# z cut between the halves of the fourth pick, low halves behind the block sums' opening additions, the last two row tiles sized together

## Chip, cores and metric

One core of a Trainium2 chip. The metric is the device time of one execution in microseconds, the median of three runs. The engines are PE (matmul), DVE, ACT, POOL and SP (which only issues transfers); each works through its own program in order and waits on semaphores.

## What is computed

Two layers over 2048 tokens of 512 numbers, each with the input added and a normalisation of each row behind it:

```python
delta = h @ gate_w.T - local_point
approx = up @ local_approx_output.T            # up = h @ up_w.T
for idx in range(6):                           # terms of a series in |delta|
    approx += (exp(log(abs(delta)) * (idx + 1) - discount[idx]) * sign_or_1 * up * keep_or_1) @ fuse_weight[:, :, idx].T
h1 = layernorm(h + approx + silu(h @ ffn_gate_w.T) * (h @ ffn_up_w.T) @ ffn_down_w.T)

inter = h1 @ c1_w.T @ c2_w.T                   # 16 numbers ("z") between, 1792 out
idx = argmax of each block of 32 of inter      # 56 blocks
out = layernorm(h1 + relu(h1 . w1[idx]) @ w2t[idx])
```

## The kernel before

The 2048 tokens are four groups of four tiles of 128 rows. A fp32 product is made of three fp16 products, of high and low halves: `x_hi*w_hi + x_hi*w_lo + x_lo*w_hi`. So whatever PE multiplies has to be split first: ACT writes the high half, POOL or DVE subtracts it for the low half.

**Stages.** The series of the first layer runs until about 116 us. Phase 1 (20 units, five per group, two halves j each) makes the first layer's wide part: gate product into bank `pa`, up product into `pb` (L522), SiLU on ACT (L1005), product on DVE (`swiglu`, L1576), high half on ACT (L1009), low half on POOL (`low`, L1123), and PE's down product (`down`, L542) one unit later. Phase 2 (28 units, seven per group, from 427 us) makes the second layer: all 1792 columns of `h1 @ w1.T` by `seven_products` (L776), a masked Relu that keeps the chosen column of each block, and the product with `w2t` (`second2`, L542, at the end `second_tile`, L865).

**z and the picks.** For each of 16 tiles PE makes z (`z_product`, L670) inside the gate product of the next unit; DVE cuts it in three bf16 pieces (`cut_z`, five small instructions, L1681 to L1689), SP transposes them (`turn_z`, L420), and PE makes four strips of 448 scores of it (`scores`, L685), alternately in the banks `pick_a` and `pick_b`. For each strip DVE runs `pick`: block maximum (L1699), hits (L1701), ranks (L1703), winners (L1705). After the fourth pick of a tile SP turns the winners. In a unit of phase 1 (`unit1` in the vector block) DVE's order is: cut of z, first product, low half of the next tile's rows (L1668), picks 0 to 2, second product, pick 3.

**Block sums.** `seven_products` uses seven block products where eight would be due, and so needs sums of blocks of the weights and of the rows. They are made by POOL in 15 jobs (`SUM_JOBS`): opening additions of high and low halves (L1172, L1174 for weights, L1177 for rows), four further additions, each waiting for the one before (L1180 to L1186, or L1188 to L1194), then ACT makes the high half of the result (`sums_high`, L1057 and L1058, or L1060) and POOL the low one (`lower_quad`, L1201 and L1202, or L1204). Six jobs lie in units of phase 1 (`JOB_IN_SWIGLU`: units 9, 12, 14, 17, 18, 19), nine in units of phase 2 (`JOB_IN_SPARSE`: units 0, 2, 3, 4, 5, 10, 12, 17, 19), where job and lowering are a unit apart.

**A unit of phase 2.** POOL: pair addition (`add_products`, L1211), lowering of the job of the unit before, a job's additions (`raise_quad`), two low halves. DVE: `mask_hidden`, which waits for the pair addition: L1834, L1841, L1844, L1846. ACT: three copies out of the banks (`take_products`: L1081, L1085, L1089), the high half of a block sum, then four Relus (L1104, L1106, twice), which wait for DVE's masks. PE waits for L1081 of a unit before it goes on with `pa` in it (`p1_taken`), and for the low halves of the unit before at the second product (`act_lo`):

```python
pe.wait_ge(p1_taken, n + 1)
if n:
    block_product(pa[:, lower], w_block(0, 1), x_block(1, 0))
```

**The end.** For the last four row tiles DVE adds the product (`take`, L1257), makes mean and variance (`moments`) and the factor 1/sqrt of the variance by shifts and refinement (`size_rows`, eleven instructions, L1642 to L1662; ten for tile 3): tiles 0 and 1 together, tile 2, then tile 3, whose product comes in two halves (L1881). ACT scales tiles 0 to 2 (L1114), DVE tile 3 (L1887), and SP stores the four tiles in order (L512).

Of the kernel before, what the change touches and what calls it, by code (L numbers as in the profile page):

```python
# [28 lines left out]
ALU = mybir.AluOpType  # L29
# [10 lines left out]
TPG = GT // P  # L40
# [75 lines left out]
def program(nc, x, x_t, ug_t, point, discount, fuse_t, w1_all, c1_t, c2_rep, w2_all, consts, out):  # L116
    ctx = ExitStack()
    with ctx:
# [218 lines left out]
        rows_sized, last_row_out = sem("rows_sized"), sem("last_row_out")  # L337

# [552 lines left out]
        def _(act):  # L891
# [219 lines left out]
            for t in range(TPG - 1):  # L1111
                tile = (GROUPS - 1) * TPG + t
                act.wait_ge(rows_sized, max(t, 1))
                act.activation(rows[:, tile, :], rows[:, tile, :], ACT.Identity, bias=row_shift[:, t:t + 1],  # L1114
                               scale=y[:, t:t + 1]).then_inc(rows_out, 1)


        @block.gpsimd
        def _(pool):
# [30 lines left out]
            def raise_quad(i):  # L1150
# [20 lines left out]
                if kind == "w":  # L1171
                    step(nc.gpsimd.tensor_tensor(quad[:, BLK:3 * BLK], *pairs[0], ALU.add))  # L1172
                    for b, at_block in enumerate((0, 3)):
                        step(nc.gpsimd.tensor_tensor(blocks[at_block], *[half[:, b * BLK:(b + 1) * BLK] for half in pairs[1]], ALU.add))  # L1174
                else:
                    for h in range(2):
                        step(nc.gpsimd.tensor_tensor(quad[:, h * 2 * BLK:(h + 1) * 2 * BLK], *pairs[h], ALU.add))  # L1177
                settle()
# [34 lines left out]
            for u in range(1, GROUPS * U1):  # L1213
                low(u, 0, u * 2)
                if u in JOB_IN_SWIGLU:
                    raise_quad(JOB_IN_SWIGLU[u])
                    lower_quad(JOB_IN_SWIGLU[u])
                low(u, 1, u * 2 + 1)
            for n in range(GROUPS * U2):
                g, u = n // U2, n % U2  # L1220
                add_products(n)
                if n - 1 in JOB_IN_SPARSE:
                    lower_quad(JOB_IN_SPARSE[n - 1])
                if n in JOB_IN_SPARSE:
                    raise_quad(JOB_IN_SPARSE[n])
                for j in range(2):
                    m = N1 + n * 2 + j
                    if g == GROUPS - 1 and u >= LATE:
                        pool.wait_ge(act_hi, m + 1)
                        nc.gpsimd.tensor_tensor(late_part(u, j, 1), act32[j], late_part(u, j, 0), ALU.subtract).then_inc(act_lo, 1)  # L1230
                    else:
                        low(GROUPS * U1 + n, j, m)


        @block.vector
        def _(dve):
# [427 lines left out]

            CUBE = 3.0 / 8.0
# [25 lines left out]
            def pick(tile, k, src):  # L1691
# [5 lines left out]
                r = rank[b].rearrange("p (b j) -> p b j", j=SPARSITY)  # L1697
# [3 lines left out]
                v.tensor_tensor(h, s, block_max[b].unsqueeze(2).broadcast_to([P, PB, SPARSITY]), ALU.is_equal).then_inc(score_used, 1)  # L1701
                dve.wait_ge(score_used, PICKS + q + 1)
# [3 lines left out]
                if k == PICKS - 1:  # L1706
                    last.then_inc(winner_ready, 1)
                else:
                    step(last)

# [62 lines left out]
            def unit1(g, u, tile, nxt=None):  # L1773

                cut_z(tile, pick_a)
# [7 lines left out]
                if nxt is not None:  # L1783
                    pick(tile, 3, pick_b)
# [87 lines left out]
            for t in range(TPG - 1):  # L1872
                take(3, sparse_ready, hid_out, [t])
                moments(3, 2, [t])
                if t:
                    size_rows((0, t)[t > 1], t + 1, rows_sized)
            last_row = rows[:, GROUPS * TPG - 1, :]
            for h, bank in enumerate(last_halves):
# [4 lines left out]
                step(v.bn_stats(stats[:, TPG - 2 + h, :], r))  # L1883
            settle()
            step(v.bn_aggr(mv[:, TPG - 1, :], small[:, (TPG - 2) * 6:TPG * 6]))
            size_rows(TPG - 1, TPG)
# [68 lines left out]
```

## Time and profile before

| | us |
|---|---|
| median of three runs (lowest, highest) | 722.35 (721.75, 722.4) |
| the profiled execution | 722.09 |
| its span | 720.3 |
| PE busy | 706.0 |
| DVE, POOL, ACT busy | 527.8, 293.3, 267.3 |
| PE's waits behind the first 120 us | 3.3 |

The span runs from the first to the last instruction of the core; the execution's own time is 1.8 us longer. The granted clock of PE is at its full level in all forty slices of the page. PE's waits of the last row are those for z, for low halves and for the copy L1081.

### The profile page before, as it was taken

To read this page: it belongs to the slowest core of one execution; us is meant where nothing else is said; L and a number is where in the kernel's file an instruction comes from. 1 tells how busy PE (TensorE), PEld (TensorE's weight loads), DVE (VectorE), ACT (ScalarE), POOL (GpSimd) and SP (SyncE) were. 2 spreads that over 40 slices of the span, in tenths; PEclk is the share of its full clock that TensorE was granted. 3 is DMA by queue.
4 is the path that set the end of the run, shared out by engine and by line. 5 is a ranking of instruction groups with operands and counts; after the bars stand their busy time and mean duration, and the time that the engine had idled before them with its cause. 6 is when DMAs were issued, how large, how long until landed. Compare 5 with 4: busy or idle time off the path is not lost.

```text
span 720.3 us, 10333 instructions
## 1 busy us (share of the span) xinstructions
PE 706.0 (98%) x3961; PEld 382.3 (53%) x3961; DVE 527.8 (73%) x983; ACT 267.3 (37%) x450; POOL 293.3 (41%) x278
## 2 busy tenths in 40 slices
PE   7999999999999999999999999999999999999996
PEld 2444444444444444444444456666666666667763
DVE  5979897796787778677787878948885778337236
ACT  1565457444812121221222224444334333443341
POOL 0452452211111161244215666897366435742330
PEclk9999999999999999999999999999999999999999
DMA  9637309401000110110000221122222101210101
GB/s 326 257 113 223 59 3 354 111 3 56 2 15 17 22 21 2 28 27 19 6 15 19 50 49 50 32 61 16 50 72 66 47 3 59 62 45 1 59 2 58
DMA packets 40833, 44.67 MB, mean 62 GB/s; under 512 B 25296, under 2 KB 33104, under 8 KB 39888
## 3 DMA queue, kind: packets, MB, share of 16 engines
q1 hardware_dynamic: 37808, 39.29, 17.8%
q0 software_dynamic: 2112, 4.19, 3.4%
q8 instruction: 31, 0.51, 0.3%
q10 hardware_dynamic: 864, 0.53, 0.2%
q14 instruction: 18, 0.15, 0.1%
HBM read 34.33 MB, written 4.42 MB: 54 GB/s over the span
## 4 chain that ended last, share of the span: by engine, by line
PE 73%; DVE 7%; POOL 5%; issue 2%; ACT 1%; DMA 0%; POOLq 0%; DVEq 0%; ACTq 0%
PE acc L542 27%; PE pb L522 14%; PE pa L522 13%; PE pb L776 7%; PE pa L776 6%; PE acc L619 2%; PE acc L865 1%; DVE big L1703 1%; POOL work L1123 1%; PE pick_a L685 1%; PE pick_b L685 1%; POOL quad L1177 1%; DVE small L1592 1%; POOL big L1130 1%; DVE big L1701 1%
## 5 line engine op out<-in xcount | busy, mean ns | idle before, releaser
L542 PE MATMUL acc<-big,work 128*128 128x512 f16 x1038 | 235.1, 379 | 1.5 <-POOL work L1123 1.5
L1123 POOL TENSOR_TENSOR work<-work 128x512 f16<-128x512 f32 x92 | 110.4, 1212 | 274.7 <-ACT work L1009 214.7
L542 PEld LDWEIGHTS acc<-big,work 128*128 128x128 f16 x1038 | 101.4, 98 | 117.4 <-POOL work L1123 2.0
L522 PE MATMUL pa<-xs,big 128*128 128x512 f16 x480 | 111.2, 379 | 0.0
L522 PE MATMUL pb<-xs,big 128*128 128x512 f16 x480 | 110.1, 379 | 0.0
L1834 DVE TENSOR_TENSOR pa<-pa,big 128x512 f32<-128x512 f32 x28 | 19.6, 699 | 83.3 <-ACT big L1089 69.0
L522 PEld LDWEIGHTS pa<-xs,big 128*128 128x128 f16 x480 | 46.1, 98 | 54.0
L522 PEld LDWEIGHTS pb<-xs,big 128*128 128x128 f16 x480 | 46.1, 98 | 53.3
L619 PE MATMUL acc<-big 128*128 128x512 f16 x336 | 73.9, 379 | 0.3 <-DVE big L1439 0.2
L1009 ACT ACTIVATE work<-work 128x512 f16<-128x512 f32 x40 | 25.2, 630 | 111.5 <-DVE work L1576 111.5
L1130 POOL TENSOR_TENSOR big<-work,big 128x512 f16<-128x512 f32 x27 | 37.0, 1387 | 65.6 <-ACT big L947 65.3
L1104 ACT ACTIVATE work<-work 128x512 f16<-128x512 f32 x52 | 32.3, 622 | 80.1 <-DVE work L1846 57.6
L776 PE MATMUL pb<-big 128*128 128x256 f16 x432 | 56.3, 273 | 0.0
L619 PEld LDWEIGHTS acc<-big 128*128 128x128 f16 x336 | 32.7, 98 | 40.3 <-POOL big L1130 1.2
L1005 ACT ACTIVATE work<-pa,sc 128x512 f32<-128x512 f32 x40 | 27.4, 684 | 62.1 <-PE pa L522 60.0
L1576 DVE SCALAR_TENSOR_TENSOR work<-pb,sc,work 128x512 f32<-128x512 f32 x40 | 29.8, 746 | 24.6 <-PE pb L522 24.5
L776 PE MATMUL pa<-xs,big 128*128 128x256 f16 x336 | 45.7, 273 | 0.4 <-ACT big L1081 0.4
L776 PEld LDWEIGHTS pb<-big 128*128 128x128 f16 x432 | 42.3, 98 | 4.9
L1705 DVE TENSOR_REDUCE big<-big 128x14 f16<-128x448 f16 x64 | 39.7, 620 | 2.2
L1703 DVE TENSOR_TENSOR big<-big,rev_wide 128x448 f16<-128x448 f16 x64 | 38.5, 601 | 2.2
L776 PEld LDWEIGHTS pa<-xs,big 128*128 128x128 f16 x336 | 32.4, 98 | 9.8 <-ACT big L1081 1.0
L1211 POOL TENSOR_TENSOR big<-big 128x256 f32<-128x256 f32 x28 | 20.8, 744 | 39.6 <-ACT big L1085 39.6
(219 smaller groups left out, 984.5 us busy)
## 6 DMA issues: line engine op xcount, KB each, us to landing
big<-in_w_all SPq DMA_DIRECT2D x2, 3840.0 KB, 17.0
big<-in_x_t SPq DMA_DIRECT2D x16, 256.0 KB, 8.6
rows<-in_x POOLq DMA_DIRECT2D x4, 1024.0 KB, 12.7
big<-spread_rows SPq DMA_DIRECT2D x16, 256.0 KB, 6.0
big<-in_w_all SPq DMA_DIRECT2D x2, 1536.0 KB, 11.3
big<-spread_rows SPq DMA_DIRECT2D x16, 192.0 KB, 4.9
out<-rows SPq DMA_DIRECT2D x3, 1024.0 KB, 4.4
big<-in_w_all SPq DMA_DIRECT2D x1, 2048.0 KB, 14.5
```

The lines of the kernel that those rows point to most:

```text
L522: mm = nc.tensor.matmul(dst[:, :], weights(wp)(kc * P, P), x_part16(g, xp, kc), start=(kc == 0 and wp == xp), stop=(kc == KC - 1 and wp == 1))
L542: mm = nc.tensor.matmul(acc[t][:, :], act_part(pair, j, ap, t * P, P), weights(wp)(0, H), start=(first and ap == wp), stop=(last and ap == 1))
L619: mm = nc.tensor.matmul(acc[t][:, :], term_part(m, tp, t * P, P), fuse_part(m, fp), start=(m == 0 and tp == fp), stop=(m == G and tp == 1))
L776: mm = nc.tensor.matmul(dst, weights(k, wp), moving(k, xp), start=(first and k == 0 and wp == xp), skip_group_check=True, stop=(k == KH - ...
L1005: act.activation(act32[j], pa[:, :], ACT.Silu, scale=gate_out[:, bass.ds(g, 1)]).then_inc(silu_ready, 1)
L1009: act.activation(act_part(pair, j, 0), act32[j], ACT.Copy).then_inc(act_hi, 1)
L1104: act.activation(late_part(u, j, 0) if late else act_part(GROUPS * U1 + unit, j, 0), act32[j], ACT.Relu, scale=HID_SCALE)
L1123: nc.gpsimd.tensor_tensor(act_part(pair, j, 1), act32[j], act_part(pair, j, 0), ALU.subtract).then_inc(act_lo, 1)
L1130: nc.gpsimd.tensor_tensor(term_part(m, 1), term[n % RING], term_part(m, 0), ALU.subtract).then_inc(term_lo, 1)
L1576: v.scalar_tensor_tensor(out=act32[j], in0=pb[:, :], scalar=up_out[:, bass.ds(g, 1)], in1=act32[j], op0=ALU.mult, op1=ALU.mult).then_inc(s ...
L1703: step(v.tensor_tensor(r, h, rev_wide[:, :].rearrange("p (b j) -> p b j", j=SPARSITY), ALU.mult))
L1705: last = v.tensor_reduce(winner[:, bass.ds((tile % 2) * P + k * PB, PB)], r, axis=AX.X, op=ALU.max)
```

## The change

1. `pick` becomes `find_hits` and `rank_hits`. In the fourth pick of a phase 1 unit that holds a job (9, 12, 14, 17, 18), the cut of the next tile's z goes between them, and the next unit's own cut is left out.
2. `raise_quad` becomes `merge_halves` (opening additions) and `raise_quad` (the four others). In phase 2 the unit's two low halves go between them; in phase 1 the order stays.
3. Tiles 2 and 3 are sized together once tile 3's moments are there: DVE writes variance plus eps, ACT takes Sqrt of the two columns, DVE takes the reciprocal and one refinement. ACT calls Sqrt once ahead, before it waits for the first sizing. ACT scales tile 2 behind this.

```diff
-            for t in range(TPG - 1):
+            def scale_row(t):
...
+            act.activation(c1_inv, disc_sb[:, 0:1], ACT.Sqrt, scale=0.0)
+            act.wait_ge(rows_sized, 1)
+            scale_row(0)
+            scale_row(1)
+            act.wait_ge(ve_ready, 1)
+            act.activation(ya[:, 2:TPG], ve[:, 2:TPG], ACT.Sqrt).then_inc(root_ready, 1)
+            act.wait_ge(rows_sized, 2)
+            scale_row(2)
...
                 if n in JOB_IN_SPARSE:
-                    raise_quad(JOB_IN_SPARSE[n])
+                    merge_halves(JOB_IN_SPARSE[n])
                 for j in range(2):
...
                         low(GROUPS * U1 + n, j, m)
+                if n in JOB_IN_SPARSE:
+                    raise_quad(JOB_IN_SPARSE[n])
...
+            def size_last_rows(t0, t1, scaled):
+
+                at = slice(t0, t1)
+                ve_, y_, ya_, half = ve[:, at], y[:, at], ya[:, at], spare[:, at]
+                settle()
+                v.tensor_scalar(ve_, mv[:, at, 1], EPS, None, ALU.add).then_inc(ve_ready, 1)
+                step(v.tensor_scalar(half, mv[:, at, 1], EPS, -0.5, ALU.add, ALU.mult))
+                dve.wait_ge(root_ready, 1)
+                step(v.reciprocal(y_, ya_))
+                settle()
+                step(v.tensor_tensor(ya_, y_, y_, ALU.mult))
+                settle()
+                step(v.tensor_tensor(ya_, ya_, half, ALU.mult))
+                settle()
+                step(v.scalar_tensor_tensor(out=y_, in0=ya_, scalar=1.5, in1=y_, op0=ALU.add, op1=ALU.mult))
+                settle()
+                v.scalar_tensor_tensor(out=row_shift[:, at], in0=mv[:, at, 0], scalar=-1.0, in1=y_,
+                                       op0=ALU.mult, op1=ALU.mult).then_inc(scaled, 1)
...
-                cut_z(tile, pick_a)
+                if g * U1 + u - 1 not in JOB_IN_SWIGLU or u == 2:
+                    cut_z(tile, pick_a)
                 swiglu(g, u, 0)
...
                 if nxt is not None:
-                    pick(tile, 3, pick_b)
+                    find_hits(tile, 3, pick_b)
+                    if g * U1 + u in JOB_IN_SWIGLU and g * U1 + u < GROUPS * U1 - 1:
+                        cut_z(nxt, pick_a)
+                    rank_hits(tile, 3)
...
-            for t in range(TPG - 1):
+            for t in range(2):
                 take(3, sparse_ready, hid_out, [t])
                 moments(3, 2, [t])
-                if t:
-                    size_rows((0, t)[t > 1], t + 1, rows_sized)
+            size_rows(0, 2, rows_sized)
+            take(3, sparse_ready, hid_out, [2])
+            moments(3, 2, [2])
...
-            size_rows(TPG - 1, TPG)
+            size_last_rows(2, TPG, rows_sized)
```

How the order moves, at three places (line, operation, out<-in, shape; `big` holds most of the working tensors, `pick_a` and `pick_b` are the banks of z and scores, `quad` the block sum in the making).

DVE, phase 1, between the second product of unit 17 and the first of unit 18, before:

```order
L1576 SCALAR_TENSOR_TENSOR work<-pb,sc,work 128x512
L1699 TENSOR_REDUCE big<-pick_b 128x14
L1701 TENSOR_TENSOR big<-pick_b,big 128x448
L1703 TENSOR_TENSOR big<-big,rev_wide 128x448
L1705 TENSOR_REDUCE big<-big 128x14
L1681 TENSOR_REDUCE big<-pick_a 128x16
L1683 CAST big<-big 128x48
L1685 TENSOR_TENSOR big<-big 128x16
L1687 CAST big<-big 128x48
L1689 TENSOR_TENSOR big<-big 128x32
L1576 SCALAR_TENSOR_TENSOR work<-pb,sc,work 128x512
```

and now:

```order
L1593 SCALAR_TENSOR_TENSOR work<-pb,sc,work 128x512
L1734 TENSOR_REDUCE big<-pick_b 128x14
L1736 TENSOR_TENSOR big<-pick_b,big 128x448
L1717 TENSOR_REDUCE big<-pick_a 128x16
L1719 CAST big<-big 128x48
L1721 TENSOR_TENSOR big<-big 128x16
L1723 CAST big<-big 128x48
L1725 TENSOR_TENSOR big<-big 128x32
L1745 TENSOR_TENSOR big<-big,rev_wide 128x448
L1747 TENSOR_REDUCE big<-big 128x14
L1593 SCALAR_TENSOR_TENSOR work<-pb,sc,work 128x512
```

The five instructions of the cut (128x16 to 128x32) moved ahead of the rank and the winners.

POOL, phase 2, unit 4 with a job of the rows, from the lowering of unit 3's job to the pair addition of unit 5, before:

```order
L1202 TENSOR_TENSOR big<-quad,big 128x768
L1177 TENSOR_TENSOR quad<-xs 128x512 x2
L1188 TENSOR_TENSOR quad<-quad 128x256
L1190 TENSOR_TENSOR quad<-quad 128x256
L1192 TENSOR_TENSOR quad<-quad 128x256
L1194 TENSOR_TENSOR quad<-quad 128x256
L1123 TENSOR_TENSOR work<-work 128x512 x2
L1211 TENSOR_TENSOR big<-big 128x256
L1204 TENSOR_TENSOR big<-quad,big 128x1024
```

and now:

```order
L1216 TENSOR_TENSOR big<-quad,big 128x768
L1187 TENSOR_TENSOR quad<-xs 128x512 x2
L1133 TENSOR_TENSOR work<-work 128x512 x2
L1202 TENSOR_TENSOR quad<-quad 128x256
L1204 TENSOR_TENSOR quad<-quad 128x256
L1206 TENSOR_TENSOR quad<-quad 128x256
L1208 TENSOR_TENSOR quad<-quad 128x256
L1225 TENSOR_TENSOR big<-big 128x256
L1218 TENSOR_TENSOR big<-quad,big 128x1024
```

The two low halves (`work<-work`) went from behind the four further additions to ahead of them; between the last of these and the lowering only the pair addition is left.

ACT at the end, behind the last Relu of phase 2; before it was one row, `rows<-rows,sc,small` three times. Now:

```order
L1107 ACTIVATE work<-work 128x512
L1118 ACT_TABLE_LOAD
L1118 ACTIVATE sc<-disc_sb 128x1
L1115 ACTIVATE rows<-rows,sc,small 128x512 x2
L1123 ACTIVATE small<-small 128x2
L1115 ACTIVATE rows<-rows,sc,small 128x512
```

One load of an activation table comes ahead of the three scalings, the Sqrt of two columns ahead of the third.

## Rows read from the trace of the kernel before

**Rows 1.** The page, part 1: busy us (share of span) and instructions per engine

```profile
PE 706.0 (98%) x3961; PEld 382.3 (53%) x3961; DVE 527.8 (73%) x983; ACT 267.3 (37%) x450; POOL 293.3 (41%) x278
```

**Rows 2.** Waits of PE: us in total, times, longest

```profile
PE acc L542 <- POOL work L1123: 1.5, 2, 0.8
...
PE pick_a L685 <- DMA big<-big: 1.4, 1, 1.4
```

**Rows 3.** Timeline 395 to 403: start us, us, engine, line, op [idle before]

```profile
395.86 0.62 DVE L1701 TENSOR_TENSOR big<-pick_b,big 128x448 f16<-128x448 f32 x1
...
398.01 0.18 DVE L1681 TENSOR_REDUCE big<-pick_a 128x16 f32<-128x32 f32 x1
...
399.13 1.12 SPq L420 DMA_TRANSPOSE big<-big  x1
...
402.26 0.36 PE L685 MATMUL pick_a<-c_stack,big 128*128 128x448 bf16 x1 [1.37 <-DMA big<-big]
...
402.66 0.62 DVE L1699 TENSOR_REDUCE big<-pick_a 128x14 f32<-128x448 f32 x1 [0.45 <-PE pick_a L685]
```

**Rows 4.** Timeline of POOL, 430 to 496, phase 2, units 0 to 6

```profile
433.95 0.73 POOL L1180 TENSOR_TENSOR quad<-quad 128x256 f32<-128x256 f32 x1
...
437.07 2.27 POOL L1123 TENSOR_TENSOR work<-work 128x512 f16<-128x512 f32 x2
...
453.37 0.73 POOL L1180 TENSOR_TENSOR quad<-quad 128x256 f32<-128x256 f32 x1
...
456.96 2.41 POOL L1123 TENSOR_TENSOR work<-work 128x512 f16<-128x512 f32 x2
...
462.15 0.67 POOL L1201 TENSOR_TENSOR big<-quad,big 128x256 f16<-128x256 f32 x1 [1.41 <-ACT big L1058]
...
472.59 0.73 POOL L1211 TENSOR_TENSOR big<-big 128x256 f32<-128x256 f32 x1
...
483.82 0.72 POOL L1211 TENSOR_TENSOR big<-big 128x256 f32<-128x256 f32 x1
...
494.84 0.72 POOL L1211 TENSOR_TENSOR big<-big 128x256 f32<-128x256 f32 x1
```

**Rows 5.** Timeline of ACT, 435 to 501

```profile
436.53 0.61 ACT L1106 ACTIVATE work<-work 128x512 f32<-128x512 f32 x1
...
455.61 0.61 ACT L1106 ACTIVATE work<-work 128x512 f32<-128x512 f32 x1
...
481.67 1.06 ACT L1060 ACTIVATE big<-quad 128x1024 f16<-128x1024 f32 x1 [0.52 <-POOL quad L1194]
...
500.72 0.37 ACT L1081 ACTIVATE big<-pa 128x256 f32<-128x256 f32 x1
```

**Rows 6.** Timeline of DVE at 441 and of PE at 501

```profile
441.23 0.70 DVE L1834 TENSOR_TENSOR pa<-pa,big 128x512 f32<-128x512 f32 x1 [2.25 <-ACT big L1089]
...
501.45 0.81 PE L776 MATMUL pa<-xs,big 128*128 128x256 f16 x6
```

**Rows 7.** Timeline of the end, 712 to 718

```profile
712.19 1.47 PE L865 MATMUL pick_b<-big 128*128 128x256 f16 x12
...
713.54 0.81 ACT L1114 ACTIVATE rows<-rows,sc,small 128x512 f32<-128x512 f32 x1 [2.07 <-DVE sc L1662]
...
714.28 0.47 DVE L1881 SCALAR_TENSOR_TENSOR rows<-pick_b,sc,rows 128x256 f32<-128x256 f32 x1
...
715.49 0.15 DVE L1642 TENSOR_SCALAR small<-small 128x1 f32<-128x1 f32 x1
...
717.28 0.55 DVE L1887 TENSOR_SCALAR rows<-rows,small 128x512 f32<-128x512 f32 x1
...
717.86 0.33 SPq L512 DMA_DIRECT2D out<-rows  x1
```

**Rows 8.** DMA issues of output rows: count, KB each, median us to landing

```profile
out<-rows SPq DMA_DIRECT2D x3, 1024.0 KB, 4.4
...
out<-rows SPq DMA_DIRECT2D x4, 256.0 KB, 2.0
```

More of the change, by code:

```diff
@@ L337, in program @@
         rows_sized, last_row_out = sem("rows_sized"), sem("last_row_out")
+        ve_ready, root_ready = sem("ve_ready"), sem("root_ready")
         W1_BEFORE = 2
@@ L1110, in _ @@
                     hidden(g, u)
-            for t in range(TPG - 1):
+            def scale_row(t):
                 tile = (GROUPS - 1) * TPG + t
-                act.wait_ge(rows_sized, max(t, 1))
                 act.activation(rows[:, tile, :], rows[:, tile, :], ACT.Identity, bias=row_shift[:, t:t + 1],
                                scale=y[:, t:t + 1]).then_inc(rows_out, 1)
+            act.activation(c1_inv, disc_sb[:, 0:1], ACT.Sqrt, scale=0.0)
[6 more added lines that the diff above has]
+            scale_row(2)
         @block.gpsimd
@@ L1148, in _, with merge_halves @@
             blocks = [quad[:, i * BLK:(i + 1) * BLK] for i in range(4)]
-            def raise_quad(i):
+            def merge_halves(i):
                 kind, at, *k = SUM_JOBS[i]
@@ L1177, in raise_quad @@
                         step(nc.gpsimd.tensor_tensor(quad[:, h * 2 * BLK:(h + 1) * 2 * BLK], *pairs[h], ALU.add))
+            def raise_quad(i):
+                kind = SUM_JOBS[i][0]
                 settle()
@@ L1215, in _ @@
                 if u in JOB_IN_SWIGLU:
+                    merge_halves(JOB_IN_SWIGLU[u])
                     raise_quad(JOB_IN_SWIGLU[u])
@@ L1689, in cut_z, with find_hits @@
                 v.tensor_tensor(pieces(6, 2), wide(z_rest, 2), pieces(3, 2), ALU.subtract).then_inc(z_cut, 1)
-            def pick(tile, k, src):
+            def find_hits(tile, k, src):
                 q = tile * PICKS + k
@@ L1696, in pick @@
                 h = hit[b].rearrange("p (b j) -> p b j", j=SPARSITY)
-                r = rank[b].rearrange("p (b j) -> p b j", j=SPARSITY)
                 dve.wait_ge(score_ready, q + 1)
@@ L1701, in pick, with rank_hits @@
                 v.tensor_tensor(h, s, block_max[b].unsqueeze(2).broadcast_to([P, PB, SPARSITY]), ALU.is_equal).then_inc(score_used, 1)
+            def rank_hits(tile, k):
+                q = tile * PICKS + k
+                b = k % 2
+                h = hit[b].rearrange("p (b j) -> p b j", j=SPARSITY)
+                r = rank[b].rearrange("p (b j) -> p b j", j=SPARSITY)
                 dve.wait_ge(score_used, PICKS + q + 1)
@@ L1709, in pick @@
                     step(last)
+            def pick(tile, k, src):
+                find_hits(tile, k, src)
+                rank_hits(tile, k)
             def w2_low(c0, c1):
@@ L1882, in _ @@
                 dve.wait_ge(banks_added, added(2, GROUPS - 1, TPG - 1) + h)
-                step(v.bn_stats(stats[:, TPG - 2 + h, :], r))
+                step(v.bn_stats(stats[:, h, :], r))
             settle()
-            step(v.bn_aggr(mv[:, TPG - 1, :], small[:, (TPG - 2) * 6:TPG * 6]))
-            size_rows(TPG - 1, TPG)
+            step(v.bn_aggr(mv[:, TPG - 1, :], small[:, 0:2 * 6]))
+            size_last_rows(2, TPG, rows_sized)
             v.tensor_scalar(row(3, TPG - 1), row(3, TPG - 1), mv[:, TPG - 1, 0:1], y[:, TPG - 1:TPG],
```

## The prediction

> **What bounds the kernel now.** The page's first part comes first: PE is busy for 706.0 of 720.3 us [rows 1]. Work on another engine counts only where PE waits for it, or behind PE's last matmul. So PE's waits are read next. Behind the start two kinds are left: two waits, 1.5 us together, of the second product for POOL's low halves (L1123), and one of 1.4 us of the scores for z [rows 2]. Then the timeline around these waits, and the end: PE's last matmul ends at 712.19 + 1.47 = 713.66, and DVE, ACT and SP work on to 720.3 [rows 7]. The three edits aim at these three places.
>
> The timeline of POOL shows a fourth thing, and the forecast hangs on it. In the units 4, 5 and 6 of phase 2 POOL's pair addition (L1211) begins at 472.59, 483.82 and 494.84, 11.23 and 11.02 us apart [rows 4]. Behind each hangs a fixed row of work: DVE's masks, ACT's four Relus, and then, in ACT's program order, the copy L1081 of the next unit, without which PE may not go on with bank pa. From the addition at 494.84 to the end of that copy at 500.72 + 0.37 = 501.09 are 6.25 us, and PE goes on at 501.45, only 0.36 us later [rows 4 to 6]. So PE is already within 0.3 us of a ring through POOL, DVE and ACT: whatever PE wins before unit 7 is waited away there unless the addition of unit 6 comes earlier as well.
>
> **Edit 1, z between the halves of the fourth pick.** No instruction is added; five cuts move ahead of two rank steps. In the unit that waited, the hits end at 395.86 + 0.62 = 396.48, the cut ran from 398.01 to 399.13 (1.12 us), and PE began the scores at 402.26, 3.13 behind the transposition's issue [rows 3]. The cut now ends at 396.5 + 1.12 = 397.6, and z arrives at 400.75 at the latest. PE could have begun at 402.26 - 1.37 = 400.89, so the wait goes: -1.4. What stands behind the cut, two rank steps and the winners that SP turns later, has no reader near; in the four other units PE did not wait for z [rows 2], and I cost the move there at nothing, since DVE's next step waits for PE's up product. If that cover were gone it would cost a few tenths each. DVE itself, though, had waited only 0.45 for PE there [rows 3], and is busy through the rest of phase 1. So DVE and POOL enter phase 2 0 to 0.45 us earlier (I take 0.3), while PE comes 1.4 earlier at most.
>
> **Edit 2, low halves behind the opening additions.** Here POOL's instructions are the same, in another order, in nine units. Before: opening additions, four further additions, low halves. Now the low halves stand in the middle, and they wait for ACT's Relus of the same unit. Three costs follow.
>
> Unit 0: the opening additions end at 433.95, the second Relu at 436.53 + 0.61 = 437.14 [rows 4, 5], now 436.85. POOL stands idle from 433.65 to the first one. The second low half (2.27 / 2 = 1.13) ends at 437.98, and the four additions take 437.07 - 433.95 = 3.12 [rows 4]: 441.1. Only then comes the pair addition of unit 1 (0.72), and DVE's mask, which began at 441.23 [rows 6], begins at 441.85: 0.6 late.
>
> Unit 2: DVE is busy from that mask to the next, so the Relus of unit 2, which ended at 455.61 + 0.61 = 456.22 [rows 5], end 0.6 later, at 456.85; POOL had ended its opening additions at 453.37 [rows 4] and waits over two us. Low half to 457.95, four additions to 461.1, where they ended at 456.96 before [rows 4]. ACT's conversion, some 1.1 [rows 5], lets the lowering begin at 462.3 instead of 462.15 [rows 4]: the slack that stood there is used up.
>
> Units 3 to 5: from the lowering to the addition of unit 4 POOL worked for 472.59 - 462.15 = 10.44 without a stop [rows 4], so that addition comes at 472.75. From here on the conversion no longer lies beside the low halves. It begins when the four additions end and takes 1.06 [rows 5] and two hand-offs; POOL has only the pair addition of 0.72 to do meanwhile [rows 4], and stands for some 0.45 per unit. Addition of unit 5: 472.75 + 11.23 + 0.45 = 484.4; of unit 6: 484.4 + 11.02 + 0.45 = 495.9, or 495.5 if a collision in unit 4 does not come back. I take 495.8, 0.95 late. The low halves themselves are done early (in unit 4 some 2 us sooner), so both waits of L542 vanish: -1.5. But the copy L1081 of unit 7 ends at 495.8 + 6.25 = 502.05, and PE goes on at 502.1 instead of 501.45 [rows 6]. **Edits 1 and 2 together: +0.65**, with the 2.9 us that they take away given back as waits of L776 for L1081 in the units 5, 6 and 7. Bounds: with the addition at 494.84, as before, it is 501.14 - 501.45 = -0.3; with another 0.45 per unit, +1.5. The later four units of the nine lie alone, so one mask comes at most a microsecond late there: nothing.
>
> Of the four additions the rows show two prices: 3.12 in unit 0 and 456.96 - 453.37 = 3.59 in unit 2, where DVE worked beside them [rows 4]. The Trainium skill ("SBUF — State Buffer", section "SBUF: two separate sides") says why such a thing can be: VectorE and GpSimd lock a port pair against each other for whole instructions, a VectorE instruction with two SBUF inputs included. The rows agree in kind; by that rule every collision in the units 3 to 5 adds to the ring, and the sum would be 723.9 (the second rival) instead of 722.5.
>
> **Edit 3, the last two tiles sized together.** One sizing of eleven instructions goes, but it does not stand on the path alone. The second half of tile 3 was taken at 714.28 [rows 7]; without the sizing DVE is free and takes it some 0.15 behind PE's end, at 713.8. From there to the first sizing step were 715.49 - 714.28 = 1.21 [rows 7]: 715.0. That step takes 0.15; then Sqrt on ACT for 2 columns, between 0.15, as such a step on DVE [rows 7], and 0.37, as 256 columns on ACT [rows 5]; I take 0.25 with two hand-offs. The nine steps that sized tile 3 took 717.28 - 715.49 = 1.79, 0.2 each [rows 7]; four (reciprocal to refinement) make 0.8: 716.25. DVE scales tile 3 from 716.3 to 716.85, 1.0 earlier than 717.28 + 0.55 [rows 7]. Tile 2, however, is now scaled after the shift (716.4) and takes ACT 0.81, to 717.25, where it ended at 714.35 before; and SP stores in order, 0.33 per issue [rows 7]. Tile 3's store is issued at 717.3 + 0.33 = 717.6 instead of 717.86: -0.25. A 256 KB store lands after 2.0, one of 1024 KB after 4.4, 0.8 per further 256 KB [rows 8]; two stores 0.33 apart may cost the second up to 0.47. I take **-0.2**; bounds -1.0 (ACT's path hidden) and +0.3. The table load and Sqrt ahead of ACT's wait lie in a pause that ends only with the first sizing, and cost nothing.
>
> **Sum.** 0.65 - 0.2 = +0.45 on the profiled execution's 722.09: 722.54. That execution lies 0.26 under the median of the three runs, 722.35, and within their range; I say 722.5. A change under 0.2% (1.44 us) can hardly be told from none in this kernel.
>
> **Rivals.**
> 1. The ring gets shorter. The collision of unit 2 (0.47) and PE's earlier arrival bring the addition of unit 6 to 494.3; PE keeps 0.3 + 0.5, and the end gives its full 1.0: 720.2. For it: contention differs in each order. Against: the idle times in the units 0 and 2 are certain.
> 2. The ring gets longer, the other side. Three collisions of 0.47 in the units 3 to 5 beside the sum: 722.5 + 1.4 = 723.9. It is slower by over 1.44 from two of them on. For it: rows 4 show one in unit 2. Against: DVE mostly waits while POOL is in its four additions.
> 3. All waits go and nothing takes their place: 722.09 - 1.4 - 1.5 - 0.2 = 719.0. PE would reach unit 7's copy at 501.45 - 2.9 = 498.55, so the addition of unit 6 would have to begin at 492.2, 2.6 sooner than now; no row shows how.
> 4. z is still late (its transposition waits for another transfer), the ring is as before: 721.9.
>
> **How the numbers follow.** Forecast 0.55, rival 1 0.17, rival 2 0.20, rival 3 0.05, rival 4 0.03. Faster: rivals 1 and 3, 0.22; slower: rival 2, 0.20; the same: 0.58. The range 720.2 to 724.0 takes in the bounds of the ring (-0.3 to +1.5) and of the end (-1.0 to +0.3) and both middle rivals; rival 3 and the outer edges are left out.
>
> **What would show it.** Right: no wait of L685 for z; no wait of L542 for L1123; waits of PE in L776 for L1081, over 2 us in all; the pair addition of unit 6 over 22.5 us behind that of unit 4; the third store issued just before the fourth. Wrong: L776 waits under 0.5 us, or a span under 719.5.

## The result, and the profile after

The change makes the kernel slower: 723.74 us (median of 8 runs) against 721.75 (8 runs of the kernel before, the three of the table above among them), a ratio of 1.0029 with a 95% interval of 1.002 to 1.0038. That is 2.0 us. The profiled execution of the changed kernel took 723.64, its span is 721.8 (721.84 in the trace, where that of before is 720.28); PE's last matmul ends at 715.21 instead of 713.66. The two profiled executions are only 1.55 us apart, since that of before (722.09) lies 0.34 above the median of its eight runs. In the experiments below two executions at a lower granted clock (824.92 us in run 1 and 745.64 of the kernel before, clock 0.851 and 0.947) are left out of the medians.

All three waits that the change aims at are gone, and others stand there. PE's waits, the changed kernel (in all, times, longest; the lines of the file have moved, L1082 is L1081 of before, L777 is L776):

```profile
PE pa L777 <- ACT big L1082: 3.2, 6, 1.1
...
PE pb L777 <- DVE work L1897: 0.7, 2, 0.5
PE pick_a L671 <- DVE big L1736: 0.3, 1, 0.3
```

Neither row of [rows 2] is left. The new first row is the copy that the ring through POOL, DVE and ACT releases. The page's first part by itself would mislead here:

```profile
PE 708.3 (98%) x3961; PEld 382.6 (53%) x3961; DVE 530.7 (74%) x969; ACT 268.7 (37%) x453; POOL 291.9 (40%) x278
```

PE is busy 2.3 us more than in [rows 1] with the same number of matmuls. Of this 1.7 lies in the first 100 us (97.28 against 95.60), which the change does not touch.

**z.** Timeline of the unit that had waited, DVE and SP, then PE (start us, us, engine, line, op):

```profile
395.50 0.62 DVE L1736 TENSOR_TENSOR big<-pick_b,big 128x448 f16<-128x448 f32 x1
396.04 0.18 DVE L1717 TENSOR_REDUCE big<-pick_a 128x16 f32<-128x32 f32 x1
...
397.25 0.38 DVE L1745 TENSOR_TENSOR big<-big,rev_wide 128x448 f16<-128x448 f16 x1
...
397.36 1.12 SPq L421 DMA_TRANSPOSE big<-big  x1
...
400.38 0.35 PE L686 MATMUL pick_a<-c_stack,big 128*128 128x448 bf16 x1
```

The cut stands between hits and ranks, its transposition is issued 1.77 us earlier than in [rows 3] (of which 0.36 is this execution's earlier start), and PE goes on without a wait.

**POOL, units 0 to 6 of phase 2**, answering to [rows 4] (L1182 and L1184 are opening additions, L1133 low halves, L1225 the pair addition, L1215 and L1218 the lowering):

```profile
434.30 2.28 POOL L1133 TENSOR_TENSOR work<-work 128x512 f16<-128x512 f32 x2 [2.30 <-ACT work L1107]
...
439.63 0.73 POOL L1225 TENSOR_TENSOR big<-big 128x256 f32<-128x256 f32 x1
...
447.99 0.75 POOL L1225 TENSOR_TENSOR big<-big 128x256 f32<-128x256 f32 x1 [1.07 <-ACT big L1086]
448.69 1.15 POOL L1182 TENSOR_TENSOR quad<-big 128x512 f32<-128x512 f16 x1
449.81 1.29 POOL L1184 TENSOR_TENSOR quad<-big 128x256 f32<-128x256 f16 x2
456.01 2.34 POOL L1133 TENSOR_TENSOR work<-work 128x512 f16<-128x512 f32 x2 [4.91 <-ACT work L1107]
...
462.88 0.67 POOL L1215 TENSOR_TENSOR big<-quad,big 128x256 f16<-128x256 f32 x1 [0.57 <-ACT big L1059]
...
473.32 0.73 POOL L1225 TENSOR_TENSOR big<-big 128x256 f32<-128x256 f32 x1
...
485.06 0.73 POOL L1225 TENSOR_TENSOR big<-big 128x256 f32<-128x256 f32 x1
486.27 2.13 POOL L1218 TENSOR_TENSOR big<-quad,big 128x1024 f16<-128x1024 f32 x1 [0.48 <-ACT big L1061]
...
496.69 0.73 POOL L1225 TENSOR_TENSOR big<-big 128x256 f32<-128x256 f32 x1
```

POOL stands idle for the Relus 2.30 us in unit 0 and 4.91 in unit 2, and 0.48 to 0.58 for ACT's conversion in each unit from 3 on. In unit 3 it had stood 1.41 for that before, in the units 4 to 6 not at all. The pair addition of unit 6, 494.84 before, begins at 496.69. What follows it, ACT and then PE in unit 7:

```profile
502.57 0.36 ACT L1082 ACTIVATE big<-pa 128x256 f32<-128x256 f32 x1
...
502.99 0.83 PE L777 MATMUL pa<-xs,big 128*128 128x256 f16 x6 [0.48 <-ACT big L1082]
```

From the addition to the end of the copy are 6.24 us (6.25 before). PE's 502.99 is 1.54 later than the row of [rows 6], and from unit 8 to the end every unit lies 1.55 later. So the whole loss is made between the first pair addition and unit 7.

**Why the Relus of unit 2 are so late** stands in DVE's timeline of the units 1 and 2 (L1885 the first step of a mask):

```profile
440.39 0.70 DVE L1885 TENSOR_TENSOR pa<-pa,big 128x512 f32<-128x512 f32 x1 [3.76 <-POOL big L1225]
...
447.98 0.16 DVE L1637 SCALAR_TENSOR_TENSOR small<-small 128x4 f32<-128x4 f32 x1
448.17 0.58 DVE L1630 SCALAR_TENSOR_TENSOR small<-small 128x4 f32<-128x4 f32 x1
448.78 1.08 DVE L1632 TENSOR_TENSOR small<-small 128x4 f32<-128x4 f32 x1
449.90 0.59 DVE L1637 SCALAR_TENSOR_TENSOR small<-small 128x4 f32<-128x4 f32 x1
...
451.76 0.68 DVE L1885 TENSOR_TENSOR pa<-pa,big 128x512 f32<-128x512 f32 x1
```

The mask of unit 1 waits for POOL's pair addition: it begins 11.49 us behind the first pair addition, where it was 10.44 before. So the normalisation of rows that DVE does next is about a microsecond later against POOL than before. Its last three small steps, 0.16 us each when nothing stands beside them, take 0.58, 1.08 and 0.59, and each ends when an instruction of POOL does: at 448.75 (pair addition until 448.73), at 449.86 (first opening addition until 449.84) and at 450.49 (the first of the next two until 450.47).

**The end** (PE, DVE, ACT, SP), answering to [rows 7]:

```profile
713.74 1.47 PE L866 MATMUL pick_b<-big 128*128 128x256 f16 x12
...
715.25 0.48 DVE L1933 SCALAR_TENSOR_TENSOR rows<-pick_b,sc,rows 128x256 f32<-128x256 f32 x1 [1.02 <-PE pick_b L866]
...
716.68 0.20 ACT L1123 ACTIVATE small<-small 128x2 f32<-128x2 f32 x1 [3.66 <-DVE small L1687]
...
717.78 0.54 DVE L1939 TENSOR_SCALAR rows<-rows,small 128x512 f32<-128x512 f32 x1
717.90 0.81 ACT L1115 ACTIVATE rows<-rows,sc,small 128x512 f32<-128x512 f32 x1 [1.01 <-DVE sc L1698]
...
718.73 0.33 SPq L513 DMA_DIRECT2D out<-rows  x1
...
719.11 0.43 SPq L513 DMA_DIRECT2D out<-rows  x1
```

From PE's end to the last store's issue are 719.11 - 715.21 = 3.90 instead of 4.20; from the issue to the end of the span 2.73 instead of 2.42. The gain of 0.3 is given back in full, since the two last stores are now 0.38 us apart.

### The profile page after: what moved, and what is told of

It reads as the page before. It is cut to its first block, busy times and chain, and to the rows that moved or that the text cites. A ratio compares the mean times of both kernels' runs of the same rounds, so it can differ in the third digit from the quotient of the medians.

```text
span 721.8 us, 10322 instructions
## 1 busy us (share of the span) xinstructions
PE 708.3 (98%) x3961; PEld 382.6 (53%) x3961; DVE 530.7 (74%) x969; ACT 268.7 (37%) x453; POOL 291.9 (40%) x278
## 4 chain that ended last, share of the span: by engine, by line
PE 69%; DVE 7%; POOL 7%; issue 3%; ACT 2%; DVEq 0%; POOLq 0%; ACTq 0%
PE acc L543 25%; PE pb L523 13%; PE pa L523 13%; PE pb L777 7%; PE pa L777 6%; PE acc L620 2%; PE acc L866 2%; POOL work L1133 2%; DVE big L1745 1%; ACT work L1107 1%; DVE pa L1885 1%; DVE work L1892 1%; PE pick_a L686 1%; DVE big L1736 1%; PE pick_b L686 1%
## 5 line engine op out<-in xcount | busy, mean ns | idle before, releaser
L1133 POOL TENSOR_TENSOR work<-work 128x512 f16<-128x512 f32 x92 | 110.4, 1211 | 292.6 <-ACT work L1010 214.2
L1885 DVE TENSOR_TENSOR pa<-pa,big 128x512 f32<-128x512 f32 x28 | 19.6, 699 | 81.4 <-ACT big L1090 52.9
L777 PE MATMUL pb<-big 128*128 128x256 f16 x432 | 56.3, 273 | 0.7 <-DVE work L1897 0.7
L777 PE MATMUL pa<-xs,big 128*128 128x256 f16 x336 | 45.7, 273 | 3.2 <-ACT big L1082 3.2
L777 PEld LDWEIGHTS pb<-big 128*128 128x128 f16 x432 | 42.1, 98 | 6.1 <-DVE work L1897 1.2
L1745 DVE TENSOR_TENSOR big<-big,rev_wide 128x448 f16<-128x448 f16 x64 | 42.1, 657 | 2.0
L777 PEld LDWEIGHTS pa<-xs,big 128*128 128x128 f16 x336 | 32.1, 98 | 13.4 <-ACT big L1082 4.6
L1107 ACT ACTIVATE work<-work 128x512 f32<-128x512 f32 x56 | 34.3, 613 | 0.0
```

The lines of the kernel that those rows point to most:

```text
L777: mm = nc.tensor.matmul(dst, weights(k, wp), moving(k, xp), start=(first and k == 0 and wp == xp), skip_group_check=True, stop=(k == KH - ...
L1107: act.activation(act32[j], act32[j], ACT.Relu, scale=HID_SCALE).then_inc(act_hi, 1)
L1133: nc.gpsimd.tensor_tensor(act_part(pair, j, 1), act32[j], act_part(pair, j, 0), ALU.subtract).then_inc(act_lo, 1)
L1745: step(v.tensor_tensor(r, h, rev_wide[:, :].rearrange("p (b j) -> p b j", j=SPARSITY), ALU.mult))
```

## The experiments

Three distances, read from each trace, carry the comparison: from the first pair addition to that of unit 4, from that to that of unit 6, and from the first to PE's last end. They don't contain what happens in phase 1, so the z cut shows in the time alone. Times are the median less that of the kernel before in the same job; the interval is that of the ratio. The first two distances are left out where DVE makes the addition of unit 4.

| kernel | first to unit 4 | unit 4 to 6 | first to PE's end | time, us | ratio, 95% |
|---|---|---|---|---|---|
| before | 41.80 | 22.25 | 282.87 | | |
| the change | 44.42 | 23.37 | 286.31 | +1.99 | 1.002 to 1.0038 |
| 1, z alone | 41.80 | 22.23 | 282.84 | -1.70 | 0.9967 to 0.9985 |
| 2, order alone | 44.42 | 23.41 | 286.34 | +3.08 | 1.0029 to 1.0056 |
| 3, z and the end | 41.81 | 22.24 | 282.87 | -1.80 | 0.9968 to 0.9987 |
| 4, new order from unit 3 | 41.78 | 23.39 | 283.68 | -0.83 | 0.9982 to 0.9999 |
| 5, old order in unit 2 | 43.18 | 23.39 | 285.09 | +0.92 | 1.0003 to 1.002 |
| 6, old order in unit 0 | 41.79 | 23.38 | 283.69 | -0.73 | 0.998 to 0.9998 |
| 7, DVE's additions | | | 281.54 | -2.53 | 0.995 to 0.9975 |
| 8, tile 3 first | 41.78 | 22.23 | 282.82 | -1.81 | 0.9964 to 0.9985 |
| 9, sums of unit 2 held | 43.08 | 23.07 | 284.66 | +0.36 | 0.9995 to 1.0013 |
| 10, DVE's addition in unit 1 | 41.77 | 23.09 | 283.37 | -1.09 | 0.9977 to 0.9995 |
| 11, 7 and 8 | | | 281.53 | -2.77 | 0.9945 to 0.9973 |
| 12, the change with 7, 8, 10 | | | 283.13 | -1.48 | 0.9973 to 0.9991 |

My theory was that POOL's new order makes the loss; the rival that the earlier z does, by letting PE run ahead of DVE.

**1. The z cut alone.**

```diff
-                cut_z(tile, pick_a)
+                if g * U1 + u - 1 not in JOB_IN_SWIGLU or u == 2:
+                    cut_z(tile, pick_a)
...
-                    pick(tile, 3, pick_b)
+                    find_hits(tile, 3, pick_b)
+                    if g * U1 + u in JOB_IN_SWIGLU and g * U1 + u < GROUPS * U1 - 1:
+                        cut_z(nxt, pick_a)
+                    rank_hits(tile, 3)
```

> Only the z cut moves; POOL keeps the order of before. Theory (the lost time is made by POOL's new order): PE enters phase 2 about 1.5 us earlier, POOL's chain of units 2 to 5 hangs on PE and moves with it, the pair addition of unit 6 begins near 493.3 instead of 494.84, and the kernel is 1.0 to 1.6 us faster than the one before; the two waits of the second product for the low halves stay, 1.4 us together. Rival (DVE enters phase 2 less early than PE, its small steps of units 1 and 2 fall under POOL's additions, and this alone makes the ring late): 0 to 1.5 us slower.

Measured: 1.70 us faster, a little more than expected, the pair addition of unit 6 at 493.28. The gain is kept whole, since POOL's chain moves with PE. The rows of before show on what it hangs: the first pair addition of phase 2 waits for a copy by ACT, and that copy for PE (ACT, then POOL, before):

```profile
430.12 0.60 ACT L1085 ACTIVATE big<-pb 128x512 f32<-128x512 f32 x1 [0.93 <-PE pb L776]
430.79 0.72 POOL L1211 TENSOR_TENSOR big<-big 128x256 f32<-128x256 f32 x1 [0.72 <-ACT big L1085]
```

DVE moves too: its last product of phase 1 begins at 425.53 instead of 426.69. Here as in the change the rank step, now behind the cut, takes 0.38 us, where it took 0.92 in the trace of before.

**2. POOL's order alone.**

```diff
-            def raise_quad(i):
+            def merge_halves(i):
...
-                    raise_quad(JOB_IN_SPARSE[n])
+                    merge_halves(JOB_IN_SPARSE[n])
...
+                if n in JOB_IN_SPARSE:
+                    raise_quad(JOB_IN_SPARSE[n])
```

> Only POOL's order moves; the z cut and the end are those of before. Theory (POOL's order): the pair addition of unit 6 comes near 497, 2 us later than before, PE goes on in unit 7 1.5 to 2.2 us later, and the kernel is as late as the whole change, 1.5 to 2.3 us slower than before. Rival (the moved z cut makes the ring late): within 0.7 us of before.

Measured: 3.08 us slower, more than I gave it; the addition of unit 6 comes at 498.60, 3.76 later. The distances are those of the whole change to 0.04 us, with the z cut or without. The rival is out. That the edits add rests on these distances; the medians (-1.70, +3.08 and -0.1 for the end, together +1.3 beside the measured +1.99) agree only within their intervals, of some 0.7 us either way and more.

**3. The z cut and the end, without the new order.** In the change the opening and the further additions become one block again, ahead of the low halves:

```diff
-            def merge_halves(i):
+            def raise_quad(i):
...
-                    merge_halves(JOB_IN_SPARSE[n])
+                    raise_quad(JOB_IN_SPARSE[n])
...
-                if n in JOB_IN_SPARSE:
-                    raise_quad(JOB_IN_SPARSE[n])
```

> The whole change without its edit of POOL's order. Theory: the gain of the z cut plus 0.05 to 0.2 us of the end: 1.1 to 1.8 us faster than before, 3 us and more faster than the whole change. Rival (the end as now sized costs time): slower than the z cut alone by over 0.3 us.

Measured: 1.80 us faster, so the end's gain of 0.1 can't be told from nothing, and it costs nothing.

**4. The new order only from unit 3 on.**

```diff
                     merge_halves(JOB_IN_SPARSE[n])
+                    if n not in (3, 4, 5, 10, 12, 17, 19):
+                        raise_quad(JOB_IN_SPARSE[n])
...
-                if n in JOB_IN_SPARSE:
+                if n in (3, 4, 5, 10, 12, 17, 19):
                     raise_quad(JOB_IN_SPARSE[n])
```

> The whole change, but in the units 0 and 2 of phase 2 POOL keeps the order of before; from unit 3 on it has the new one. Theory (two parts of about equal size: POOL standing idle for the Relus in the units 0 and 2, worth some 2.5 us of the pair addition of unit 4, and 0.5 to 0.6 us per unit for ACT's conversion and for collisions in the units 3 to 5): the pair addition of unit 4 begins near 470.9, that of unit 6 near 494.2, the kernel is 0.6 to 1.2 us faster than before and 0.4 to 0.8 slower than with the order of before in all units. Rival 1 (the stall per unit makes all of the loss): within 0.5 us of the whole change. Rival 2 (in the units 3 to 5 the new order is a gain, as meant, since the low halves come earlier there): 2 to 3 us faster than before.

Measured: 0.83 us faster, 0.97 less than in run 3. The distances part the loss in two: 2.62 us arise up to unit 4 and go with the units 0 and 2; 1.14 arise in the units 4 and 5, and 0.82 to 1.16 in every other run with POOL's additions and the new order there. The 0.36 us by which PE was behind the copy in unit 7 [rows 5, 6] cover some of it: in the change the two distances grow by 3.74, the third by 3.44.

**5 and 6. One of the two units in the old order**, as in 4, with another list: first run 5, which has the old order in unit 2, then run 6, which has it in unit 0.

```diff
+                    if n not in (0, 3, 4, 5, 10, 12, 17, 19):
```

```diff
+                    if n not in (2, 3, 4, 5, 10, 12, 17, 19):
```

> The whole change, but POOL keeps the order of before in unit 2 alone. Theory (the two units work together: unit 0 makes DVE's mask of unit 1 a microsecond late, so DVE's small steps fall under POOL's opening additions of unit 2 and the Relus of unit 2 come 2.6 us late; only a POOL that waits for those Relus turns this into lost time): without the wait in unit 2 the conversion of unit 2 is early, and the kernel is like the one with the old order in both units, 0.3 to 1.0 us faster than before, its pair addition of unit 6 within 0.5 us of 22.9 us behind that of unit 4. Rival (each unit costs its own share): unit 0 costs about half of the 2.6 us between the whole change and the version with both units old, so 0.3 to 0.8 slower than before.

> The whole change, but POOL keeps the order of before in unit 0 alone. Theory (both together): DVE's mask of unit 1 is in time, its small steps are done before POOL's opening additions of unit 2 begin, the Relus of unit 2 come 2.6 us earlier than in the whole change, POOL waits for them some 2 us instead of 4.9, and the lowering of unit 2 begins within 0.3 us of where it would with the old order: 0.3 to 1.0 us faster than before. Rival (the wait in unit 2 is the loss, whatever unit 0 does): 0.5 to 1.5 slower than before.

Measured: run 6 as the theory said, all of the 2.62 us are back. Run 5 came out as the rival said: 1.24 of them are back. What I had left out is that DVE stays late by itself. Run 5, DVE's mask of unit 3, and POOL's low halves of that unit:

```profile
462.43 0.69 DVE L1887 TENSOR_TENSOR pa<-pa,big 128x512 f32<-128x512 f32 x1
```

```profile
466.67 2.44 POOL L1133 TENSOR_TENSOR work<-work 128x512 f16<-128x512 f32 x2 [0.74 <-ACT work L1107]
```

33.30 us behind the first pair addition, where it was 30.77 before: DVE carries the lateness of unit 2 into unit 3, where POOL, in its new order, waits for the Relus again. So unit 0's order is the root; unit 2's costs nothing alone, and 1.24 us on top of it.

**9. POOL holds the opening additions of unit 2 until DVE is through its small steps** (until it has put out the first masked half of that unit, which stands behind them).

```diff
+                    if n == 2:
+                        pool.wait_ge(pa_masked, 3)
                     merge_halves(JOB_IN_SPARSE[n])
```

> The whole change with one wait more: POOL holds its opening additions of unit 2 until DVE has put out the first masked half of that unit, so that they no longer stand beside DVE's small steps (POOL is idle for 4.9 us in that unit). Theory (the three small steps of 0.58, 1.08 and 0.59 us took 0.16 each before, because POOL's additions stand beside them, and DVE hands this on): the steps take 0.2 us again, DVE's mask of unit 2 and all behind it come 1.4 to 1.9 us earlier, the pair addition of unit 4 comes within 43.2 us of that of unit 0 instead of 44.42, and the kernel is 1.0 to 1.9 us faster than the whole change, 0.0 to 0.9 slower than before. Rival (the small steps are slow for another reason, or DVE's lateness alone counts): as slow as the whole change, or slower by the wait, 1.8 to 2.5 slower than before.

Measured: 1.63 us faster than the change, by one added wait. POOL's pair addition of unit 2 and DVE, run 9:

```profile
448.17 0.73 POOL L1225 TENSOR_TENSOR big<-big 128x256 f32<-128x256 f32 x1 [1.08 <-ACT big L1086]
448.35 0.58 DVE L1632 SCALAR_TENSOR_TENSOR small<-small 128x4 f32<-128x4 f32 x1
448.96 0.16 DVE L1634 TENSOR_TENSOR small<-small 128x4 f32<-128x4 f32 x1
449.15 0.16 DVE L1639 SCALAR_TENSOR_TENSOR small<-small 128x4 f32<-128x4 f32 x1
...
450.27 0.69 DVE L1887 TENSOR_TENSOR pa<-pa,big 128x512 f32<-128x512 f32 x1
```

Two of the steps are back at 0.16; the first still meets the pair addition (448.17 to 448.90) and ends with it, at 448.93. The mask of unit 2 begins 21.19 us behind the first pair addition, against 22.86 in the change and 20.21 before. So of its 2.65 us of lateness 1.67 was POOL standing beside small steps; the rest is the late mask of unit 1.

**10. The change, with the pair addition of unit 1 made by DVE.**

```diff
+ADD_ON_VECTOR = (1,)
...
+                if n not in ADD_ON_VECTOR:
                     add_products(n)
...
+                if n in ADD_ON_VECTOR:
+                    dve.wait_ge(p57_taken, n + 1)
+                    settle()
+                    v.tensor_tensor(p1_and_57[:, HT:GT], p57_kept[:, 0:HT], p57_kept[:, HT:GT], ALU.add).then_inc(p57_added, 1)
                 dve.wait_ge(p57_added, n + 1)
```

> The whole change, POOL's new order in all units, but DVE makes the pair addition of unit 1 itself. Theory (all of the loss in the units 0 to 4 comes through one link: the four further additions of unit 0 stand ahead of the pair addition of unit 1, which releases DVE's mask): the mask of unit 1 no longer waits for POOL, the pair addition of unit 4 comes 41.8 us behind that of unit 0 as before the change instead of 44.42, and the kernel is 2.2 to 2.9 us faster than the whole change, 0.4 to 1.0 faster than before, as with the old order in unit 0. Rival (POOL's idle time in the units 0 and 2 counts by itself): within 1.0 us of the whole change.

Measured: 1.09 us faster than before, a little more than expected, 41.77 to unit 4. Run 10, DVE and POOL:

```profile
437.98 0.96 DVE L1888 TENSOR_TENSOR big<-big 128x256 f32<-128x256 f32 x1 [1.54 <-ACT big L1087]
439.15 0.70 DVE L1891 TENSOR_TENSOR pa<-pa,big 128x512 f32<-128x512 f32 x1 [0.20 <-ACT big L1091]
```

```profile
434.10 2.28 POOL L1134 TENSOR_TENSOR work<-work 128x512 f16<-128x512 f32 x2 [2.31 <-ACT work L1108]
...
438.74 0.79 POOL L1201 TENSOR_TENSOR quad<-quad 128x256 f32<-128x256 f32 x1
```

POOL waits for the Relus of unit 0 as long as in the change (2.31 us) and ends its four additions at 438.74 + 0.79; DVE's mask of unit 1 begins before that. One link, the pair addition behind the four additions, made the whole loss of 2.62 us. POOL's idle time in the units 0 and 2 costs nothing by itself.

**7. Run 3 with DVE's pair additions in the units 4 to 7**: the edit of run 10 with other units.

```diff
+ADD_ON_VECTOR = (4, 5, 6, 7)
```

> The z cut and the new end, POOL's order of before, and the pair additions of the units 4 to 7 made by DVE, which waits in these units anyway. Theory (POOL's load in the units 3 to 5 is what is late there): 0.7 us less per unit for POOL, so both waits for the low halves (0.77 and 0.69 us) and the waits for the copy go: 1.2 to 1.9 us faster than the same kernel with POOL's additions, 2.9 to 3.7 faster than before. Rival (the ring through ACT and DVE is as long with DVE's addition, since DVE's copy and its hand-off take as long): within 0.4 us of the kernel with POOL's additions.

Measured: 2.53 us faster than before, less than the 2.9 to 3.7 expected, and 0.73 more than run 3 gained in its own job, where I had expected 1.2 to 1.9 more. In the trace PE's end comes 1.33 earlier against the first pair addition than in run 3. Some 0.4 us of that is lost outside the span: in every execution of the runs 7 and 11 the time is 2.2 us longer than the span, in run 12 2.0, in all other kernels 1.8. What makes this no view shows. PE's waits behind phase 1, run 7:

```profile
PE pa L778 <- ACT big L1083: 0.4, 2, 0.2
PE acc L544 <- POOL work L1134: 0.3, 1, 0.3
```

This is what the change was after: the two waits for the low halves, 1.5 us together, shrink to one of 0.3, and no wait takes their place.

**8. Run 3, tile 3 stored ahead of tile 2; 11, this and run 7 together.**

```diff
-            for t in range(TPG):
+            for t in (0, 1, 3, 2):
```

> The z cut and the new end, POOL's order of before; SP issues the store of tile 3 ahead of that of tile 2. Theory (in the end of the change tile 2, scaled last by ACT until 718.71, holds up the store of tile 3, ready at 718.32): the last store is issued near 0.4 us earlier, 0.2 to 0.5 us faster than the same kernel with the order of the change. Rival (the two stores share what moves them, and the last one lands when both are through): no change.

> The z cut and the new end, POOL's order of before, DVE's pair additions in the units 4 to 7, and the store of tile 3 issued ahead of that of tile 2. Theory: both gains add, 0.2 to 0.5 us faster than with the pair additions alone, 2.8 to 3.5 faster than before. Rival (the store's gain is not there when PE ends earlier): as with the pair additions alone, 2.3 to 2.7 faster.

Measured: in run 8 the last store is issued 3.53 us behind PE's end (715.01 and 711.48) and the span ends 6.25 behind it, 6.64 in run 3. So the profile shows 0.4 us; the medians (-1.81 against -1.80 in another job) don't. Run 11 is the fastest of all, 718.85 us, 2.77 under the kernel before; that it beats run 7 is not settled.

**12. The whole change with all that helped**: DVE's additions in the units 1 and 4 to 7, tile 3 stored first.

```diff
+ADD_ON_VECTOR = (1, 4, 5, 6, 7)
...
+            for t in (0, 1, 3, 2):
```

> The whole change, POOL's new order included, with DVE's pair additions in the units 1 and 4 to 7, and the store of tile 3 issued ahead of that of tile 2. Theory (the new order costs time only where a pair addition stands behind the four further additions on POOL): no pair addition that PE needs is left behind them, PE's waits for the copy are under 0.6 us together, and the time is within 0.4 us of the same kernel with POOL's order of before, 2.4 to 3.2 faster than before the change. Rival (POOL's stop of some 0.6 us per unit for ACT's conversion costs time whoever adds, through the lowering of the sums that unit 7 needs): 0.6 to 1.2 us slower than with the order of before.

Measured: 1.3 us slower than run 11, each taken against the kernel before in its own job; in the trace PE's end comes 1.60 later against the first pair addition. That is the rival, and a little more than the 0.6 to 1.2 it gave. The theory falls here: the new order costs time even where no pair addition stands behind it. Run 12, PE's waits, and POOL's lowering of the last sums ahead of unit 7:

```profile
PE pb L778 <- POOL big L1219: 1.2, 1, 1.2
...
PE pa L778 <- ACT big L1083: 0.8, 2, 0.6
```

```profile
495.17 2.13 POOL L1219 TENSOR_TENSOR big<-quad,big 128x1024 f16<-128x1024 f32 x1 [1.17 <-ACT big L1062]
```

POOL now stands 1.26, 1.17 and 1.17 us for ACT's conversion in the units 4 to 6, which the low halves cover in run 11. These 3.60 us are nearly all of the 3.71 by which this lowering begins later than in run 11, against the first pair addition, and so the sums of unit 7 become the next thing that is late.

## Where the prediction was right and where wrong

The time, 723.74, lies in the range, by 0.26 us; but I forecast no change (722.5), and it is slower, by 2.0 us; to a loss clear of noise I gave a chance of 0.20. That it lies in the range is luck, since two large errors of opposite sign, summed up below, partly cancel. The noise I had set too wide: I held 1.44 us for the least that can be told from none, and 0.83 (run 4) can be, if only just. It is near the time of the second rival, and not by its mechanism: in the units 4 and 5 the ring got 1.12 us longer, where my own steps gave 0.8 to 0.9 and three collisions would have given 1.4 more.

- **Edit 1.** The wait of L685 went, as said (-1.4 forecast, -1.70 measured in run 1). Wrong was the step "DVE and POOL enter phase 2 0 to 0.45 us earlier": the first pair addition comes 1.54 us earlier in run 1. I took DVE's wait of 0.45 us for POOL's too, though POOL's first addition hangs on PE by way of ACT. So the gain is not eaten by the ring, as I had it; POOL's chain begins earlier as well, and run 1 keeps all.
- **Edit 2, unit 0.** Right: the pair addition of unit 1 forecast for 441.1 (on the clock of before), 441.51 in run 2; DVE's mask 0.6 late forecast, or 0.9 without the 0.3 of earlier start in it, 1.04 measured.
- **Edit 2, unit 2.** This is the step that failed: "DVE is busy from that mask to the next, so the Relus of unit 2 end 0.6 later". They begin 2.64 later (454.78 against 454.03, with 1.89 for the earlier start). A busy DVE hands on what it gets and adds to it: its small steps slid under POOL's opening additions, and that is 1.67 of it (run 9). The pair addition of unit 4 came 2.62 late, where I had 0.16. I looked for collisions in the units 3 to 5, where the rule was in my mind, and not where the edit moves DVE.
- **Units 3 to 5 and the ring.** Right in kind and near in size: 0.45 per unit forecast for the conversion, 1.12 for the two units measured, of which POOL's row gives the conversion 0.58 + 0.48 = 1.06; both waits of L542 gone; L777 waits 3.2 us; from the addition of unit 6 to the copy 6.23 to 6.25 us in every trace that has this link, 6.25 forecast.
- **Edit 3.** -0.2 forecast, nothing in the trace: from PE's end to the end of the span 6.63 us, 6.62 before. The issue was met (-0.3 against -0.25); with another store just ahead the span ends 0.31 later behind it, within the 0.47 that I had set as its bound.

With the measured terms the sum is -1.54 (run 1), +3.47 (run 2's third distance) and +0.01: +1.94, beside 1.99. Two large errors of opposite sign lay in the forecast: 1.2 us too little gain (1.54, where I let 0.3 reach POOL and DVE), and 2.5 too little loss (the addition of unit 6 3.76 late, where I had 0.95 beside those 0.3).

On the collisions the Trainium skill ("SBUF — State Buffer", section "SBUF: two separate sides") says that VectorE with two SBUF inputs and a GpSimd instruction that reads SBUF lock each other out, and that the one that comes later "fully blocks" until the other's instruction ends. The trace agrees: steps of 0.16 us end 0.02 to 0.03 behind POOL's instructions. So in these rows such a collision costs the remainder of POOL's instruction, not a share of the step; for small steps that is many times their length.

How the 1.12 us of the units 4 and 5 are made up can be read from POOL's row, since POOL itself is the ring there. From the pair addition of unit 4 to that of unit 6 it stands 1.06 us for the conversion, where before it stood none; its work and its other idle time differ by 0.06. Collisions moved, but hardly grew: the low halves take 2.72 and 2.42 us instead of 2.27 and 2.26, while the first of the further additions, 1.15 in unit 4 before, takes 0.72. Still open: no run takes the conversion's wait away by itself, and none moves a job to another unit.

## What to carry to other kernels

When instructions are put in another order on a helper engine, look for the instruction there that releases another engine, and ask what now stands ahead of it; in this kernel the four additions ahead of one pair addition cost 2.6 us, and moving that one addition to the engine that waits for it gave them all back. An engine that is busy does not absorb a delay: shift its whole row of small steps in the timeline and look what they now lie beside. And when a stage's helper moves with the bound engine, a gain upstream is kept; check what its chain hangs on before writing the gain off.

## What was not expected of the hardware

Steps of DVE on 128x4 numbers, 0.16 us long, took up to 1.08 us beside POOL's additions, and taking POOL away by a wait (run 9) brought two of three back to 0.16.

Not every step is held so. The cut of z in the kernel before shows both kinds (POOL and DVE):

```profile
434.76 0.73 POOL L1182 TENSOR_TENSOR quad<-quad 128x256 f32<-128x256 f32 x1
435.01 0.20 DVE L1683 CAST big<-big 128x48 bf16<-128x48 f32 x1
435.25 0.27 DVE L1685 TENSOR_TENSOR big<-big 128x16 f32<-128x16 f32 x1
...
435.79 0.55 DVE L1689 TENSOR_TENSOR big<-big 128x32 bf16<-128x32 f32 x1
```

The CAST runs through beside POOL in the 0.20 us that it takes alone. The TENSOR_TENSOR of 0.18 ends 0.03 behind POOL's addition, and that of 0.19 ends 0.04 behind the next one (435.57 + 0.73). All fourteen traces say the same. Small steps of DVE (up to 48 columns) began 644 times while a TENSOR_TENSOR of POOL had over 0.2 us left: the 186 of TENSOR_TENSOR, SCALAR_TENSOR_TENSOR and fp32 TENSOR_SCALAR all ended 0.01 to 0.05 behind POOL's instruction, and the 458 of TENSOR_REDUCE, CAST, BATCH_NORM_AGGREGATE and int32 TENSOR_SCALAR took no longer than alone.

The span ended 2.73 us behind the issue of a 256 KB store that stood 0.38 us behind another, and 2.42 behind one that stood alone.
